# Second attention: the second copy of the keys' high part made by GpSimd from the first one

**Profiler page.** The page is one execution under the profiler, slowest core; times in us unless marked ns, Lnnn a source line. Parts: engine busy times, 40 slices in busy tenths (PEclk is TensorE's granted clock), DMA queues, the critical chain, the costliest instruction groups (busy, mean ns, idle before and its releaser), DMA issues.

```text
span 239.2 us, 4468 instructions; the slowest of 8 cores (236.2 to 239.2 us)
## 1 busy us (share of the span) xinstructions
PE 219.2 (92%) x1528; PEld 148.5 (62%) x1528; DVE 162.3 (68%) x389; ACT 144.9 (61%) x252; POOL 112.4 (47%) x188
## 2 busy tenths in 40 slices
PE   6698799899999999989689799999999999888995
PEld 6576475554646553528566566666768585655985
DVE  2697979987898675634655874858668584907561
ACT  2035332576865657666369789796877868555062
POOL 8473567999900005700530063738274554732062
PEclk9999979999999999999999999999999999999999
DMA  5999401010010000000001202354453626250001
GB/s 133 251 260 285 154 0 45 3 44 1 3 44 1 3 0 3 0 3 1 0 0 32 59 0 47 18 71 26 64 32 55 45 52 62 34 36 3 0 0 47
DMA packets 9926, 11.46 MB, mean 48 GB/s; under 512 B 1392, under 2 KB 7280, under 8 KB 9776
## 3 DMA queue, kind: packets, MB, share of 16 engines
q1 hardware_dynamic: 9904, 11.17, 24.8%
HBM read 6.32 MB, written 0.26 MB: 28 GB/s over the span
## 4 chain that ended last, share of the span: by engine, by line
PE 64%; SPq 10%; DVE 10%; ACT 6%; DMA 5%; issue 4%; POOL 0%; DVEq 0%; ACTq 0%
PE bank L761 7%; PE bank L726 6%; PE bank L770 6%; PE bank L968 6%; PE bank L920 4%; PE bank L954 4%; DMA b_q<-b_k 3%; PE bank L956 3%; PE bank L995 3%; ACT b_k L1231 3%; PE bank L847 2%; SPq L433 2%; SPq L415 2%; PE bank L937 2%; DMA a_probs<-b_recip_den 1%
## 5 line engine op out<-in xcount | busy, mean ns | idle before, releaser
L1401 DVE TENSOR_REDUCE a_neg_max<-bank 128x1 f32<-128x512 f32 x64 | 41.9, 684 | 8.6 <-PE bank L726 8.3
L1178 ACT ACTIVATE a_probs<-bank 128x512 f32<-128x512 f32 x64 | 36.3, 600 | 18.3 <-PE bank L761 17.3
L584 POOL TENSOR_SCALAR_AFFINE_SELECT a_probs<-a_probs 128x256 f32<-128x256 f32 x32 | 13.4, 419 | 47.7 <-ACT a_probs L1250 45.9
L557 POOL TENSOR_TENSOR f_rstd<-f_var,minus_half 128x2 f32<-128x2 f32 x8 | 5.5, 705 | 47.6 <-DVE f_var L1448 47.6
L954 PE MATMUL bank<-b_q,b_k 128*128 128x512 f32 (+1 forms) x64 | 22.3, 359 | 1.1 <-ACT a_probs L1250 0.6
L1520 DVE SCALAR_TENSOR_TENSOR b_k<-bank,later_consts,b_k 64x512 fp32r<-64x512 f32 x16 | 12.0, 748 | 16.1 <-ACT b_k L1231 16.0
L1231 ACT ACTIVATE b_k<-bank,later_consts 64x512 fp32r<-64x512 f32 x32 | 21.9, 684 | 0.8
L920 PE MATMUL bank<-b_k,b_q 128*128 128x256 f32 (+1 forms) x64 | 19.2, 361 | 1.2 <-ACT b_k L1231 0.3
L732 PE MATMUL bank<-a_select 128*128 128x256 f32 x126 | 20.2, 291 | 0.0
L732 PEld LDWEIGHTS bank<-a_select 128*128 128x128 f32 x126 | 18.3, 194 | 2.7 <-ACT a_select L1269 0.8
L956 PE MATMUL bank<-b_q,b_k 128*128 128x512 f32 (+1 forms) x64 | 19.6, 324 | 0.0
(11 more groups left out here) (192 smaller groups left out, 521.2 us busy)
## 6 DMA issues: line engine op xcount, KB each, us to landing
b_q<-b_q SPq DMA_DIRECT2D x8, 256.0 KB, 3.5
x_all<-in_x_all SPq DMA_DIRECT2D x3, 512.0 KB, 9.7
a_probs<-b_recip_den SPq DMA_DIRECT2D x48, 32.0 KB, 3.4
b_raw<-in_wqk_b SPq DMA_DIRECT2D x1, 1024.0 KB, 14.4
wide_consts<-in_wide SPq DMA_DIRECT2D x1, 704.0 KB, 12.6
x_all<-in_x_all SPq DMA_DIRECT2D x2, 256.0 KB, 4.4
fc_q<-in_fc_q SPq DMA_DIRECT2D x2, 256.0 KB, 12.3
b_raw<-in_wv_b SPq DMA_DIRECT2D x1, 512.0 KB, 10.2
```

The costliest lines, as they stand in the source:

```text
L1178: nc.scalar.activation(PR[kt][:, p, :], score_bank(n)[:], ACT.Exp, scale=SCALE_A).then_inc(exp_done, 1)
L1401: nc.vector.tensor_reduce(NMW[g % 2][:, qt, 32 * p:32 * p + 1], pM[n % 3][:], AX.X, ALU.max, negate=True)\
```

**Timings so far.**

- median of 3 runs: 241.27 us (240.66 to 242.55)
- the profiled execution: 241.24 us, span on its slowest core 239.2 us
- spans of the eight cores: 236.2 to 239.2 us
- PE busy: 219.2 us, 92%
- DVE busy: 162.3 us, 68%
- ACT busy: 144.9 us, 61%
- POOL busy: 112.4 us, 47%
- chain that ended last: PE 64%, SPq 10%, DVE 10%, ACT 6%, DMA 5%, issue 4%

**Task.**

```python
def _L0_attn_b_ref(residual, Wq, Wk, Wv, Wo, bq, bk, bv, bo):
    q = jnp.einsum('bsd,hda->bhsa', residual, Wq) + bq[None, :, None, :]
    k = jnp.einsum('bsd,hda->bhsa', residual, Wk) + bk[None, :, None, :]
    v = jnp.einsum('bsd,hda->bhsa', residual, Wv) + bv[None, :, None, :]
    scores = jnp.einsum('bhsa,bhta->bhst', q, k) * (1.0 / jnp.sqrt(64.))
    masked = jnp.where(causal, scores, jnp.float32(-100000.0))
    pattern = jax.nn.softmax(masked, axis=-1)
    z = jnp.einsum('bhst,bhta->bhsa', pattern, v)
    return jnp.einsum('bsha,had->bsd', z, Wo) + bo
```

**Patch.** ScalarE no longer writes the lower half of `K1`. It writes partitions 0 to 63 only, and GpSimd copies these to partitions 64 to 127, one copy of 64 x 512 for each head, after it has seen that head's write. TensorE's product for the maxima of a pair waits for the copies (`keys_doubled`) where it waited for ScalarE's writes. The copies of pair 0 stand in GpSimd's order ahead of the last addition of the bias to x, those of pair 1 behind it, and those of pair `i+2` behind the sums of pair `i`. VectorE's low part of the keys waits for its head's one write, where it waited for two.

```diff
--- before.py
+++ after.py
@@ -302,6 +302,7 @@
         k_mm = sem("b_k_mm")
         b_hi = sem("b_hi")
         b_lo = sem("b_lo")
+        keys_doubled = sem("b_keys_doubled")
         copied = [sem(f"b_copied{r}") for r in R]
         stacks_set = sem("b_stacks_set")
         rows_picked = sem("b_rows_picked")
@@ -331,8 +332,7 @@
         def hi_count(i, qk, h):
 
 
-            before = 3 * h if i == 0 else (1 + qk) * h + 2 * qk
-            return 6 * i + before + (1 + (2 * qk if i == 0 else qk))
+            return 4 * i + 1 + (2 * h + qk if i == 0 else 2 * qk + h)
 
         F = FeedForward(nc, ctx, RAW, pairs, (bank[4], bank[2]))
 
@@ -598,6 +598,14 @@
                     cols = slice(P + k * P, N - P)
                     nc.gpsimd.tensor_tensor(DS[h][:, cols], DS[h][:, cols], PB[h][:, k * 3 * P:k * 2 * P + 2 * P],
                                             ALU.add).then_inc(den_step, 1)
+
+            def double_keys(i):
+
+                for h in R:
+                    pool.wait_ge(b_hi, hi_count(i, 1, h))
+                    wait(pool, st_filled, 4 * (i - 1))
+                    nc.gpsimd.tensor_copy(K1[i % 2][DB:, h, :], K1[i % 2][0:DB, h, :].bitcast(F32)).then_inc(keys_doubled, 1)
+                pool.wait_ge(keys_doubled, 2 * i + 2)
 
             nc.gpsimd.memset(MINUS_HALF[:], -0.5).then_inc(pool_set, 1)
             nc.gpsimd.memset(ZERO[:], 0.0).then_inc(pool_set, 1)
@@ -640,13 +648,19 @@
             root3(0, 0)
             bias_out(0, 0)
             root3(0, 1)
+            double_keys(0)
             bias_out(0, 1)
+            pool.wait_ge(F.x_biased, FU)
+            double_keys(1)
             for i in range(NP - 1):
                 for h in R:
                     mask_probs(i, h, 0)
                     den_first(i, h)
                     mask_probs(i, h, 1)
                     den_rest(i, h)
+                if i + 2 < NP:
+                    pool.wait_ge(den_step, 6 * i + 6)
+                    double_keys(i + 2)
 
             for h in R:
                 for part in range(2):
@@ -900,10 +914,10 @@
             def smax_unit(i, h, part):
                 r = i % 2
                 if h == 0 and part == 0:
-                    pe.wait_ge(b_hi, hi_count(i, 1, 0))
+                    pe.wait_ge(keys_doubled, 2 * i + 1)
                     pe.wait_ge(b_lo, i * 4 + (1 if i == 0 else 2))
                 elif h == 1 and part == 0:
-                    pe.wait_ge(b_hi, hi_count(i, 1, 1))
+                    pe.wait_ge(keys_doubled, 2 * i + 2)
                     pe.wait_ge(b_lo, i * 4 + (3 if i == 0 else 2))
                 elif h == 0 and part == 1 and i > 0:
                     pe.wait_ge(b_lo, i * 4 + 4)
@@ -1227,10 +1241,9 @@
                 act.wait_ge((q_mm, k_mm)[qk], i + 1)
                 wait(act, st_filled, 4 * (i - 1))
                 for h in heads:
-                    for half in range(1 + qk):
-                        nc.scalar.activation(dst[r][half * DB:(half + 1) * DB, h, :], projected_b(i, qk)[h * DB:(h + 1) * DB, :],
-                                             ACT.Identity, bias=later(bias)[0:DB, 2 * i + h:2 * i + h + 1])\
-                            .then_inc(b_hi, 1)
+                    nc.scalar.activation(dst[r][0:DB, h, :], projected_b(i, qk)[h * DB:(h + 1) * DB, :],
+                                         ACT.Identity, bias=later(bias)[0:DB, 2 * i + h:2 * i + h + 1])\
+                        .then_inc(b_hi, 1)
 
             def max_rows(i):
 
```

**After the run.** Faster: a run takes 0.81% less time than it did.

The changed kernel took 240.36 us (median of 18 runs) against 241.84 us for the kernel before on the same chips (18 runs): ratio 0.9919, 95% interval 0.9891 to 0.9948, about 2.0 us faster (1.3 to 2.6 us by the interval). The prediction was 239.2 us from a time before of 241.27 us, that is 2.1 us faster.

A forecast was written before the change was run, and what follows sets the result against it. A 10.8 us loop through eight DMAs was taken to limit each pair's gain: 1.0 us over about five pairs, plus 0.6 us at the start and 0.5 us in the first two, sum 2.1 us, giving 239.2 us, range 237.4 to 241.2.

The forecast's parts named there:

- The sum behind the number: Whole kernel: 1.0 us over about five pairs, 0.6 us at the start, 0.5 us in the first two pairs; 2.1 us.
- The two freed writes: Attention b, each pair: two ScalarE writes of 0.70 us go, so head 1's low part starts about 1.4 us earlier.
- A copy on GpSimd: Attention b: each 512-column copy takes 0.7 to 1.1 us within GpSimd's 4.70 us idle time; masks and sums should not move.
- the way to the slower side: Attention b: simultaneous copies and VectorE instructions slow each other, giving 244.9 us; slower by over 1% had chance 0.09.
- The 3.6 us: Attention b: cost over six pairs if each pair's chain grew by 0.6 us, most of one copy.
- A loop through the eight DMAs: Attention b, reciprocal through DMAs and normalisation to next reciprocal: 10.8 us against 11.03 us per pair, so 0.2 us gained each.
- At the start 0.6 us: Start of attention b: VectorE's queue ahead of the maxima shortens by a 0.70 us write; 0.6 us gained.
- in the first two pairs 0.5 us: First two pairs of attention b: ScalarE's 1.4 us come before the exponentials; 0.5 us gained.

**Why the prediction was right, and where its sum was not.**

The prediction was about 2.1 us faster, and the kernel became 2.0 us faster by the ratio of 0.9919 (interval 0.9891 to 0.9948; the medians are 240.36 and 241.84 us). The direction was right, and so was the reading that the eight DMAs which spread the reciprocals limit what a pair can gain. The sum behind the number was not: it gave 1.0 us to five pairs that gained nothing, and 0.5 us to the first pairs, which gained 0.9. The terms as measured add up to 1.5 us and not to 2.1. The kernel time's interval (1.3 to 2.6 us) holds both, so that 2.0 us came out so near to 2.1 is in part luck.

**The main cause.** ScalarE lost one 0.68 us write for each head of each pair, and this shortened the way into the second attention: counted from ScalarE's first write of its queries, the first reciprocal of the denominators starts at 22.34 us where it started at 23.84 us, 1.50 us earlier in the mean, and each core lies within 0.02 us of its kernel's mean. With the copies moved for the first three pairs alone the kernel was 1.6 us faster (ratio 0.9935, 0.9905 to 0.9965) and that reciprocal started at 22.34 us as well. With the copies moved for the last five pairs alone nothing was gained (0.9991, 0.9955 to 1.0027).

**Step by step.**

- *The two freed writes let VectorE take the low part of the keys (the remainder beside ScalarE's high part) of a pair's second head about 1.4 us earlier.* Right. Both low parts now run back to back, and VectorE's idle time ahead of them fell from 16.1 to 6.0 us over the kernel.
- *A copy on GpSimd costs 0.7 to 1.1 us and falls into its idle time.* It cost 0.607 us, under the range: the copy has four times the columns of the one it was scaled from (292 ns) and took 2.1 times as long. It did fall into idle time: the mask that follows still starts upon the exponentials.
- *Two engines may slow each other (the way to the slower side).* The keys' low part took 748 ns before and 747 ns after, with a GpSimd copy running beside it for 549 of its 607 ns in the mean. The 3.6 us did not come. The two engines did slow each other at another place, the normalisation beside a GpSimd mask: 5 of 40 normalisations took 0.71 to 0.94 us where the others took 0.69 to 0.70, and the way from the normalisation's start to the reciprocal's end grew by 0.02 us in the mean (2.67 to 2.69).
- *A loop through the eight DMAs, which spread a pair's reciprocals over the partitions for its normalisation, limits each pair to a gain of 0.2 us, 1.0 us in all.* The loop was the right limit, its size was wrong, and this is the term that failed: five pairs took 55.34 us before and 55.57 us after, a gain of nothing. The prediction made the loop 10.8 us long, of 8.2 us from the reciprocal through the DMAs to the normalisation and 2.6 us from there to the next reciprocal's end. The 8.2 us were read at the last of these crossings (8.12 us in the mean of the cores before, 8.16 after). Between the pairs it takes 8.42 us after the change, where VectorE waits for the DMAs each time. With the 2.69 us that the second part takes, the loop needs 11.1 us, which is what a pair took already (11.07 us). A sign of it stood in the trace of the kernel before: the crossings between its pairs took 8.40 us, and VectorE stood over 0.1 us for the DMAs in 20 of 40. In the last crossing the 256 KB copy of the queries is no longer behind the eight DMAs in the queue; that this is the difference is likely but was not tried.
- *At the start 0.6 us, in the first two pairs 0.5 us.* 0.57 us came by the time TensorE turns the first maxima (6.95 to 6.38 us), as said; 0.93 us came in the first pairs where 0.5 us was given. There, no reciprocals are spread yet, and TensorE's waits for what stood behind ScalarE's writes went.

That last point can be read in TensorE's rows of the first pair. Before, core 6 (its first write of the queries starts at 126.73 us):

```profile
138.31 0.40 PE L920 MATMUL bank<-b_k,b_q 128*128 128x256 f32 x2
...
139.08 0.44 PE L920 MATMUL bank<-b_k,b_q 128*128 128x384 f32 x1 [0.25 <-DVE b_k L1520]
...
139.79 0.50 PE L920 MATMUL bank<-b_k,b_q 128*128 128x512 f32 x1 [0.19 <-ACT x_all L1221]
...
140.17 0.47 PE L954 MATMUL bank<-b_q,b_k 128*128 128x512 f32 x1
```

After, core 7 (first write at 127.03 us):

```profile
138.03 0.40 PE L934 MATMUL bank<-b_k,b_q 128*128 128x256 f32 x2
...
138.31 0.42 PE L934 MATMUL bank<-b_k,b_q 128*128 128x384 f32 x1
...
138.61 0.47 PE L934 MATMUL bank<-b_k,b_q 128*128 128x512 f32 x1
...
138.97 0.47 PE L968 MATMUL bank<-b_q,b_k 128*128 128x512 f32 x1
```

From the first to the last of these rows 1.86 us passed before and 0.94 us after. The low part of the second head is there in time, and so are ScalarE's copies of the values, which stood behind four writes of the keys (2.82 us) and now stand behind two (1.40 us).

**Why ten more microseconds of slack bought nothing.** Before the change two loops ran almost level: one through ScalarE's writes, VectorE and TensorE, the other through the DMAs. The change shortened the first, and the second kept the pace; in each pair VectorE now stands 1.4 to 1.6 us in the mean of the cores for the DMAs, as long as the two freed writes. This was shown by halving the DMAs (the reciprocals of the second head left out), after which VectorE no longer waited for them between the pairs in either kernel: in the kernel before, five pairs went from 55.34 to 54.90 us only, held by the first loop; in the changed kernel they went from 55.57 to 52.99 us. The change is then worth 1.9 us over the five pairs, against nothing with all eight DMAs. Making the DMAs longer (four of 64 KB that land after 6.4 us, for eight of 32 KB that land after 3.4 us) lengthened a pair from 11.07 to 13.10 us in the kernel before.

**What to carry to other kernels.**

A loop that crosses a DMA has to be sized in the middle of the steady stage: 0.3 us in a loop of 11 us, most of it the difference between the last crossing and the others, decided here whether five pairs gain 0.2 us each or nothing. Add up the measured terms as well as the total: a total can agree within its interval while its terms do not. When a stage is paced by two loops of nearly equal length, taking work from one gives only the difference; look for the gain where the second loop is not closed yet, here ahead of the first pair's reciprocal. Markers counted from a common event on all eight cores resolved 0.02 us at the first reciprocal, where the kernel time carried an interval of 1.4 us.

**What the runs showed of the hardware that was not expected.**

**Of a GpSimd mask and a VectorE product of two tensors of SBUF, the one that begins second takes longer; a GpSimd copy beside VectorE's low part does not.** The kernel after, core 0, GpSimd's masks (407 ns when alone):

```profile
166.92 0.95 POOL L584 TENSOR_SCALAR_AFFINE_SELECT a_probs<-a_probs 128x256 f32<-128x256 f32 x1 [1.87 <-ACT a_probs L1263]
...
189.29 0.77 POOL L584 TENSOR_SCALAR_AFFINE_SELECT a_probs<-a_probs 128x256 f32<-128x256 f32 x1 [1.88 <-ACT a_probs L1263]
```

The normalisations (Z times the spread reciprocals, both in SBUF) ran here from 166.91 and from 189.10 us, for their usual 0.69 us: the mask that began 0.01 us behind one took 0.95 us, the one that began 0.19 us behind took 0.77 us. On core 6 the mask began first, by 0.01 us, and the normalisation took longer:

```profile
189.24 0.41 POOL L584 TENSOR_SCALAR_AFFINE_SELECT a_probs<-a_probs 128x256 f32<-128x256 f32 x1 [1.88 <-ACT a_probs L1263]
189.25 0.94 DVE L1581 TENSOR_TENSOR a_probs<-a_probs 128x512 f32<-128x512 f32 x1 [1.72 <-DMA a_probs<-b_recip_den]
```

Over the eight cores and five crossings, in the changed kernel 33 masks that began up to 0.44 us into a normalisation ended 0.26 to 0.27 us after it. Where the mask began first, it kept its 0.41 us, and five normalisations took 0.71 to 0.94 us, the longer the later the mask had begun. The kernel before shows the first case too (a mask of 0.59 us that began 0.37 us into the product); the change brought the two closer together, as the normalisation now waits until the mask is due. The keys' low part reads one tensor of PSUM and one of SBUF, besides the bias of one column, and beside it the copies took 604 to 612 ns and the low parts 741 to 754 ns, as without copies (742 to 754). The Trainium skill, SBUF — State Buffer, section "Who interferes with whom", says that a VectorE instruction with two SBUF inputs contends with a GpSimd instruction that reads SBUF and one with at most one SBUF input, outside the two-port modes, does not; both halves agree with the traces here (0.77 to 0.95 us for 0.41 in the rows above, 607 ns copies beside 747 ns low parts).

**Half as many broadcasting DMAs of twice the size landed later.** Four DMAs of 64 KB from one row to 128 partitions held the issuing queue 3.97 us and landed after 6.4 us each; eight of 32 KB to 64 partitions held it 5.14 us and landed after 3.4 us each. The way from a reciprocal's end to its normalisation grew by 1.75 us in the mean (8.40 to 10.15). The 256 KB copy behind them landed after 7.4 us where it took 3.6 us. Partitions and bytes of one DMA doubled together, so these runs do not say which of them the landing follows.

**One core that falls behind hides a gain.** In the changed kernel with half the DMAs, core 5's TensorE was granted half of full speed, the lower of its two levels (1.2 of 2.4 GHz), for 6.8 us from about 29 us on, and core 4's was granted full speed. In the 19.8 us before, core 5's TensorE had been busy 16.44 us and core 4's 17.95 us. Core 5:

```profile
29.20:35.80 6.60, 5.04 (x16) 3.29 (x16) 3.71 (x14) 1.37 (x2) 3.79 (x6) 0.50 0.01 4
```

Core 4 in the same stretch:

```profile
29.20:35.80 6.60, 6.38 (x44) 4.25 (x41) 6.46 (x25) 2.55 (x4) 4.51 (x7) 1.00 0.16 39
```

(Busy time and count of PE, PEld, DVE, ACT and POOL, granted clock, DMA share, GB/s.) Core 5 started attention b's first write at 127.86 us, core 4 at 123.12 us, and core 5's span, 236.4 us, was the kernel's. Half of 6.8 us is 3.4 us, so the clock alone does not account for the whole lag of 4.7 us; where the rest was lost was not taken apart.
